# Second attention: scores by 32-row products, computed straight and transposed, through a ring of five banks

## The diff under test

In L2 the masked copies go: keys and queries are each copied four times, masked to one head of every batch (`by_head`), by ScalarE. A unit is now one product over 32 rows (one batch's rows) by 512 columns (four heads x 128). Every unit is computed twice: straight (queries in rows, for the maxima alone) and transposed (keys in rows). The negated maxima are brought into rows by a product with `neg_ident`, split into a high and a low bf16 part, and added to the transposed scores by one small bf16 product per head. ScalarE then exponentiates a whole unit at once, and the result goes straight to the products with the values and with ones, whose sums are inverted as exp(-ln). A mixed set holds two straight units of group j+1 and two transposed units of group j; the scores' units rotate through five PSUM banks. The additions to X are done once per group. In L1 the PReLU of the values leaves GpSimd; from the third half on, PReLU is two ScalarE activations and one VectorE operation.

```diff
-    kz = at(G * HEADS, J, T)
-    by_query = at(3, HALF)
-    softmax = at(3, 4, HEADS)
+    by_head = at(2, HEADS, N)
+    prob2 = at(3 * G, HALF)
+    RING2 = 5
+    PARTS2 = ((0, 0), (1, 0), (1, 1))
+    def bank2(unit):
+        return (unit + 2) % RING2
 # TensorE
-    nc.tensor.matmul(bank, CB("identb"), CB("mask_above")...)
-    for h in range(HEADS):
-        nc.tensor.matmul(bank[:, h * P:(h + 1) * P], q[:, j, 0:P], kz[:, g * HEADS + h, j, 0:P], ...)
...
-    for i in range(4):
-        nc.tensor.matmul(ps[:, 3 + v % 3, ...], by_query[:, v % 3, ...], W("ident"), is_transpose=True, ...)
+    def masks2(part, units, mask):
+        for unit in units:
+            if unit >= RING2:
+                drained, count = DRAINED2[unit - RING2]
+                pe.wait_ge(s[drained], count)
...
+            if part != 1:
+                nc.tensor.matmul(ps[:, bank2(unit), :], CB("identb"), CB(mask)...to_broadcast([P, HEADS, P]), ...)
+    def scores2(j, part, g):
+        nc.tensor.matmul(ps[:, bank2(...), :], q2[rows, j, qt * P:(qt + 1) * P], kh[rows, :, j, kt * P:(kt + 1) * P], ...)
+    def turned_scores2(j, part, g):
+        nc.tensor.matmul(ps[:, bank2(...), :], k2[rows, j, kt * P:(kt + 1) * P], qh[rows, :, j, qt * P:(qt + 1) * P], ...)
+    def offsets2(j, part, batches):
+        for h in range(HEADS):
+            for g in batches:
+                nc.tensor.matmul(ps[:, bank2(...), h * P:(h + 1) * P],
+                                 CB("own_row")[rows, i:i + 1].to_broadcast([C, P]), offset2[rows, :], ...)
+    def values2(j, part, batches):
+        for bank, weights2, done in ((6, None, s["den"]), (5, vt, s["pv"])):
+            for g in batches:
+                for h in range(HEADS):
+                    nc.tensor.matmul(ps[C * h:C * h + C, bank, c0:c0 + P], <ones32 or values>,
+                                     prob2[:, G * part + g, h * P:(h + 1) * P], ...)
+    for j in range(J - 1):
+        max_rows2(j)
+        mixed2(j, 0)
+        if j > 0:
+            values2(j - 1, 2, (0, 1))
+        mixed2(j, 1)
+        mixed2(j, 2)
+        values2(j, 0, (2, 3))
+        values2(j, 1, (2, 3))
+        if j > 0:
+            out2(j - 1)
+        mixed2(j, 3)
+        values2(j, 2, (2, 3))
+        mixed2(j, 4)
+        mixed2(j, 5)
+        values2(j, 0, (0, 1))
+        values2(j, 1, (0, 1))
+    # then the twelve transposed units of the last group, and what is left of the values
 # ScalarE
-    for h in range(heads):
-        nc.scalar.activation(by_query[...], ps[...], ACT.Exp, bias=..., scale=HD ** -0.5, accum_out=...)
-    nc.scalar.activation(prob6[:, v % 6, :], ps[:, 3 + v % 3, :], ACT.Copy)
+    nc.scalar.activation(prob2[:, G * part + g, :], ps[:, bank2(...), :], ACT.Exp, scale=HD ** -0.5)
 # VectorE
-    nc.vector.tensor_tensor(rows, rows, softmax[:, v % 3, 3, 0:heads]...to_broadcast(...), ALU.mult)
+    nc.vector.reduce_max(max2[:, part, g, :], ps[:, bank2(...), :]..., AX)
+    nc.vector.tensor_tensor(halves(oat)[1 - pair], halves(den)[1 - pair], ps[:, 5, :], ALU.mult)
 # L1
-    nc.gpsimd.tensor_scalar(out1, biased, 0.0, W("L1_aa"), ALU.min, ALU.mult)
-    nc.gpsimd.tensor_scalar(positive, biased, 0.0, None, ALU.max)
-    nc.gpsimd.tensor_tensor(out1, out1, positive, ALU.add)
+    nc.scalar.activation(halves(pm[:, i, :])[h], ps[:, bank, :], ACT.Identity, bias=slopes[:, i, 1:2], scale=...)
+    nc.scalar.activation(halves(pr[:, i, :])[h], ps[:, bank, :], ACT.Relu, bias=bias1)
+    nc.vector.scalar_tensor_tensor(out1, biased, slopes[:, i, 0:1], out1, ALU.mult, ALU.add)
```

More of the change, by code:

```diff
@@ L212, in hybrid_block, with count_s2, count_t2, unit_s2 @@
         qrs = at(N)
-        kz = at(G * HEADS, J, T)
-        by_query = at(3, HALF)
-        softmax = at(3, 4, HEADS)
+        by_head = at(2, HEADS, N)
+        prob2 = at(3 * G, HALF)
+        max2 = at(3, G, HEADS)
+        max_copies = at(P)
+        high2 = at(P // 2).bitcast(BF16)
+        offset2 = at(P // 2).bitcast(BF16)
+        RING2 = 5
+        PARTS2 = ((0, 0), (1, 0), (1, 1))
+        def count_s2(j, part, g):
+            if j == 0:
+                return G * part + g
+            return 3 * G * j + 6 * (g // 2) + 2 * part + g % 2
+        def count_t2(j, part, g):
+            if j == J - 1:
+                return 3 * G * j + G * part + ORDER_T.index(g)
+            return 3 * G * j + 6 * (1 - g // 2) + 2 * part + g % 2
+        def unit_s2(j, part, g):
+            if j == 0:
+                return G * part + g
+            return 3 * G + 6 * G * (j - 1) + G * (3 * (g // 2) + part) + g % 2
+        def unit_t2(j, part, g):
+            if j == J - 1:
+                return 3 * G + 6 * G * j + G * part + ORDER_T.index(g)
+            return 3 * G + 6 * G * j + G * (3 * (1 - g // 2) + part) + 2 + g % 2
+        def bank2(unit):
+            return (unit + 2) % RING2
+        DRAINED2 = {unit_s2(j, part, g): ("L2 max", count_s2(j, part, g) + 1) for j in range(J) for part in range(3) for g in range(G)}
+        DRAINED2.update({unit_t2(j, part, g): ("L2 exp", count_t2(j, part, g) + 1)
+                         for j in range(J) for part in range(3) for g in range(G)})
+        assert sorted(DRAINED2) == list(range(6 * B))
         nm = W("L1_waT").bitcast(BF16).rearrange("p (a b) -> p a b", a=2)
@@ L665, in max_rows1 @@
                                               W("neg_ident"), start=True, stop=True, skip_group_check=True)
-                mm.then_inc(s["L1 max rows"], 1)
+                mm.then_inc(s["max rows"], 1)
             def offsets1(j):
-                pe.wait_ge(s["L1 offsets"], j + 1)
+                pe.wait_ge(s["offsets"], j + 1)
                 for g in ORDER_T:
@@ L744, in _ @@
             pe.wait_ge(s["L2 weights"], 1)
[L745 to L754, removed]
@@ new lines, in _ @@
+            for h, to in enumerate(((2, 3, 4, 0), (6, 7, 1, 5))):
+                pe.wait_ge(s["normalised"], 3 + h)
+                for bank, w in zip(to, (wqkv[:, 1, :], wrot[:, 1, :], wqkv[:, 0, :], wrot[:, 0, :])):
+                    mm = nc.tensor.matmul(ps[:, bank, :], w, halves(xn)[h], start=True, stop=True)
+                    if bank in (3, 0, 7, 5):
+                        mm.then_inc(s["L2 proj"], 1)
+            q2, k2 = (qk[:, i, :].rearrange("p (j t) -> p j t", j=J) for i in range(2))
@@ new lines, in _ @@
+            qh, kh = (by_head[:, i].rearrange("p h (j t) -> p h j t", j=J) for i in range(2))
+            def masks2(part, units, mask):
[3 more added lines that the diff above has]
+                        pe.wait_ge(s[drained], count)
+                    if unit == 4:
+                        pe.wait_ge(s["L2 rotated"], 4)
+                    if part != 1:
+                        nc.tensor.matmul(ps[:, bank2(unit), :], CB("identb"), CB(mask).unsqueeze(1).to_broadcast([P, HEADS, P]),
+                                         start=True, stop=False, skip_group_check=True)
@@ new lines, in offsets2 @@
+            def offsets2(j, part, batches):
+                pe.wait_ge(s["offsets"], J + j + 1)
+                qt = PARTS2[part][0]
+                for h in range(HEADS):
+                    for g in batches:
+                        rows, i = slice(C * g, C * (g + 1)), qt * HEADS + h
+                        mm = nc.tensor.matmul(ps[:, bank2(unit_t2(j, part, g)), h * P:(h + 1) * P],
+                                              CB("own_row")[rows, i:i + 1].to_broadcast([C, P]), offset2[rows, :],
+                                              start=False, stop=(h == HEADS - 1), skip_group_check=True)
+                        if h == HEADS - 1:
+                            mm.then_inc(s["L2 scores T"], 1)
@@ new lines, in max_rows2 @@
+            def max_rows2(j):
+                pe.wait_ge(s["L2 max copies"], j + 1)
+                if j >= 2:
+                    pe.wait_ge(s["L2 added"], j - 1)
+                nc.tensor.matmul(ps[:, 7, 0:P], max_copies, W("neg_ident"), start=True, stop=True, skip_group_check=True)\
+                    .then_inc(s["max rows"], 1)
+            def values2(j, part, batches):
+                own = 2 * j + (0 if batches[0] == 2 else 1)
+                last = own == 2 * J - 1
+                if part == 0 and own > 0 and not last:
+                    pe.wait_ge(s["attended"], J + own)
+                for g in batches:
+                    pe.wait_ge(s["L2 exp"], count_t2(j, part, g) + 1)
+                (qt, kt) = PARTS2[part]
+                for bank, weights2, done in ((4 if last else 6, None, s["den"]), (3 if last else 5, vt, s["pv"])):
+                    for g in batches:
+                        for h in range(HEADS):
+                            c0 = g % 2 * T + qt * P
+                            mm = nc.tensor.matmul(ps[C * h:C * h + C, bank, c0:c0 + P],
+                                                  W("ones32") if weights2 is None else weights2[:, j * TT + kt, C * g:C * g + C],
+                                                  prob2[:, G * part + g, h * P:(h + 1) * P],
```

(163 more changed lines are left out.)

204 lines of the change are left out of this document (49 added, 155 removed).

## The computation

```python
# L1: attention over 256 tokens; queries, keys and values are 1x1 convolutions with PReLU
# L2, per batch, S=256 tokens, DIM=32, 4 heads of 8:
q = proj(wq, A_q, B_q); k = proj(wk, A_k, B_k); v = proj(wv, A_v, B_v)
q, k = rope(q), rope(k)
scores = einsum('bhqd,bhkd->bhqk', q, k) / sqrt(8)
scores = where(causal, -inf, scores)
attn = softmax(scores)
out = einsum('bhqk,bhkd->bhqd', attn, v)   # -> (B, S, 32)
t = t + out @ wo.T
```

## The kernel as it stood

| | before |
|---|---|
| time, median of 3 | 677.87 us |
| profiled execution, its time / its span | 674.66 us / 672.8 us |
| TensorE busy | 490.6 us (73%) |
| ScalarE busy | 311.8 us (46%) |
| VectorE busy | 290.6 us (43%) |
| GpSimd busy | 15.9 us (2%) |
| chain that ended last | PE 62%, ACT 16%, DVE 11%, issue 7% |
| L1 attention | about 160 to 193 us of the span |
| L2, from its first projection to the last addition to X | 199.72 to 327.95 us |

### Its profile

One profiled execution on the slowest core, in us unless ns is written; L12 is line 12 of the kernel. 1 busy time (PEld: TensorE's weight loads), 2 busy tenths in 40 slices (PEclk: granted clock), 3 DMA queues, 4 the chain that ended last, 5 costly groups with the idle time before them and its releaser, 6 DMA issues.

```text
span 672.8 us, 11027 instructions
## 1 busy us (share of the span) xinstructions
PE 490.6 (73%) x4118; PEld 264.9 (39%) x4122; DVE 290.6 (43%) x714; ACT 311.8 (46%) x1041; POOL 15.9 (2%) x15
## 2 busy tenths in 40 slices
PE   5566666668876899999846666666578899899534
PEld 3222222224433676666323333333323554355211
DVE  1322222226527788888450000000037895577543
ACT  3333333334445777777423333333365455745411
POOL 0000000002200000000000000000030000000000
PEclk9555555558799899999965555555587999989976
DMA  5000000000000000000000000000031110000000
GB/s 198 1 1 1 1 0 1 1 0 1 2 1 0 1 1 1 1 2 1 0 1 0 1 0 1 1 0 1 0 68 38 38 25 2 1 1 2 1 11 33
DMA packets 8383, 7.49 MB, mean 11 GB/s; under 512 B 3202, under 2 KB 8066, under 8 KB 8196
## 3 DMA queue, kind: packets, MB, share of 16 engines
q1 hardware_dynamic: 8324, 6.70, 3.3%
HBM read 4.99 MB, written 0.52 MB: 8 GB/s over the span
## 4 chain that ended last, share of the span: by engine, by line
PE 62%; ACT 16%; DVE 11%; issue 7%; POOL 1%; DMA 1%; SPq 1%; DVEq 1%; ACTq 0%
PE ps L374 17%; ACT arena L395 11%; PE ps L332 4%; PE ps L341 4%; PE ps L998 2%; PE ps L791 2%; PE ps L961 2%; PE ps L774 2%; PE ps L778 2%; PE ps L350 2%; PE ps L977 2%; DVE arena L1571 2%; PE ps L965 2%; PE ps L805 2%; DVE arena L1580 2%
## 5 line engine op out<-in xcount | busy, mean ns | idle before, releaser
L374 PE MATMUL ps<-arena,wsb 16*16 16x16 f32 (+1 forms) x1024 | 131.3, 206 | 103.8 <-ACT arena L395 102.9
L395 ACT ACTIVATE arena<-ps 16x16 f32<-16x16 f32 (+1 forms) x512 | 96.0, 188 | 183.6 <-PE ps L374 183.6
L374 PEld LDWEIGHTS ps<-arena,wsb 16*16 16x16 f32 (+1 forms) x1024 | 76.5, 118 | 192.5 <-ACT arena L395 184.6
L1236 ACT ACTIVATE arena<-ps,arena 128x128 f32<-128x128 f32 (+1 forms) x128 | 52.3, 417 | 29.0 <-DVE arena L1572 28.9
L404 DVE TENSOR_TENSOR X<-X,ps 128x128 f32<-128x128 f32 x8 | 2.3, 288 | 137.5 <-PE ps L341 137.5
L1344 ACT ACTIVATE arena<-ps 128x512 f32<-128x512 f32 x72 | 40.9, 595 | 28.2 <-PE ps L965 25.8
L1720 DVE TENSOR_TENSOR arena<-arena,ps 128x512 f32<-128x512 f32 x64 | 42.0, 682 | 18.9 <-ACT arena L1344 15.1
L1571 DVE TENSOR_REDUCE arena<-ps 128x2 f32<-128x512 f32 (+1 forms) x48 | 33.0, 688 | 16.3 <-PE ps L774 8.8
L791 PE MATMUL ps<-wsb,arena 128*128 128x128 f32 x192 | 30.8, 284 | 11.6 <-DVE arena L1580 11.5
L778 PE MATMUL ps<-arena 128*128 128x256 f32 x128 | 35.1, 398 | 0.0
L1580 DVE TENSOR_TENSOR arena<-arena 128x512 f32<-128x512 f32 x48 | 33.2, 692 | 1.6
(11 more groups left out here) (287 smaller groups left out, 771.3 us busy)
## 6 DMA issues: line engine op xcount, KB each, us to landing
wsb<-weights SPq DMA_DIRECT2D x1, 2061.5 KB, 9.2
arena<-w SPq DMA_DIRECT2D x20, 64.0 KB
arena<-xn SPq DMA_DIRECT2D x9, 128.0 KB, 2.6
wsb<-weights SPq DMA_DIRECT2D x1, 549.5 KB, 4.4
X<-x SPq DMA_DIRECT2D x1, 512.0 KB, 3.5
out<-arena SPq DMA_DIRECT2D x2, 256.0 KB, 2.3
arena<-w_biases SPq DMA_DIRECT2D x20, 17.0 KB
csb<-consts SPq DMA_DIRECT2D x1, 128.0 KB, 9.1
```

Of the source, the lines that this page charges most:

```text
L374: nc.tensor.matmul(step_columns(k, rows, r), w_state, states[0:rows, :, :, t].rearrange("p g j -> p (g j)"), start=False, stop=True, skip_ ...
L395: nc.scalar.activation(states[0:rows, :, :, t + 1].rearrange("p g j -> p (g j)"), step_columns(t // STEP_BANK, rows, t % STEP_BANK), func) ...
L1236: ins = nc.scalar.activation(by_query[:, u % 3, h * width:(h + 1) * width], ps[:, u % 3, h * width:(h + 1) * width], ACT.Exp, bias=softmax ...
```

## On the chip

Change in run time: -4.5%.

The kernel after takes 646.12 us (median of 4 runs, 643.96 to 653.41), the kernel before 678.17 us (median of 4, 677.34 to 678.67): ratio 0.9547, 95% interval 0.9468 to 0.9627. The gain was forecast, but the time lies 9 us under the range of 655 to 671 us, and the gain by these medians, 32.1 us, is twice the 15.4 us that were forecast.

The account below looks back on a forecast made before the run. TensorE was taken to bound L2's loop. Three groups at 23 us, prologue 22 and last group 22 gain 15 us in L2; L1 gains 1, issue gaps cost 0.5: 677.9 - 15.4 = 662.5 us, range 655 to 671.

Parts of the forecast that it names:

- The sum for the second attention: L2: prologue about 22 us, three groups 69, last group about 22; ends near 313 in place of 328, 15 us gained.
- TensorE bounds L2's loop: so TensorE's work per group sets the time.: L2's loop before: TensorE busy 9.26 to 9.63 of 10 us sets the time, 27 us per group of twelve units.
- The same sentence of the kernel after, on which the sum was built.: L2's new loop: TensorE's work per group sets the time; ScalarE and VectorE, about 10 and 11.5 us per group, have slack.
- 19 us of TensorE work per group.: L2's new loop: score waves 5.4 us, masks 3.5, value and ones products 6.5, offsets 2.5, plus output and maxima rows.
- 4 us per group waiting for the ring of five banks.: L2's new loop: between sets without values, TensorE waits for two maxima and an exponential; 4 us added, 23 per group.
- Prologue 22 us, rest 22 us.: L2's start (rotation, head copies, twelve maxima, value projection) about 22 us; last group with exposed inversion and output about 22.
- 1 us for the first attention.: L1: losing its GpSimd waits gains 1 us.
- 0.5 us given back for issue gaps, and nothing for the rest of the program.: Whole kernel: 0.5 us given back for issue gaps; no gain counted outside L2 and L1.
- The rival: the ring chains every set through maxima and exponential, the clock halves, 684 us.: L2's mixed sets: TensorE idle time halves the granted clock, a group takes 30 us, about 684 us; slower had 0.09.

## Looking back

### Why the gain came, and why the prediction was right in direction and wrong in size

**Main cause.** The second attention took 105.9 us in place of 128.2; that is 22.3 of the 30.3 us by which the profiled span is shorter. Its loop took 6.60 us per batch before and takes 5.1 us now. The new loop is paced by TensorE: per group of four batches it has about 18.0 us of work and 2.5 us of waits, and 14 us of added TensorE work made the stage 14.0 us longer. The old loop took 26.4 us per group, and it was paced by a closed chain through TensorE and VectorE, with the next chain, through ScalarE, less than 2% shorter. Three runs of the old kernel show that less work for TensorE, for VectorE or for both is worth little there: with half of the transposes left out a batch took 6.53 us, with VectorE's multiplication left out 6.48 us, with both left out 6.48 us, and in all three the chain of waits ran through ScalarE's exponentials. The change took work out of every one of these chains: the transposes (TensorE), the multiplication (VectorE), and the accumulator readings, the short exponentials and the copies out of PSUM (ScalarE). That ScalarE's share was the needed third is what the chains point to; it is argued and not shown, as ScalarE's work alone was not taken away in a run.

**Which step failed.** The sum for the second attention, which came out 7.4 us too long. Its loop was put at 69 us and took 62.6, since the waits for the ring of banks were put at 4 us per group and were 2.5, and the work at 19 us and was 18.0; and what follows the loop was put at 22 us and took 17.8. Apart from the sum, its reason for the old loop's pace was wrong too. Each is taken up below.

**"TensorE bounds L2's loop: so TensorE's work per group sets the time."** Wrong of the kernel before. It rested on TensorE's busy share, 9.26 to 9.63 of 10 us. With half of the transposes out, that share fell to 8.5 to 8.8 and the loop kept its pace. The chain of waits had the answer: each batch's 6.60 us held 1.65 us of VectorE, behind which TensorE's next products waited, though other products filled most of that time and TensorE sat idle for only about 0.4 us of it. By the Trainium skill (Perfetto Trace Analysis, Identifying the Most-Contended Engine), the busy share of the products is no good measure of how near a kernel is to TensorE's limit; this case agrees, as a share above 9 of 10 stood beside a loop that did not follow TensorE's work.

**The same sentence of the kernel after, on which the sum was built.** Right in the main. 14 us of added TensorE work lengthened the stage by 14.0 us; 25.7 us of added VectorE and ScalarE work lengthened it by 4.6 us. So the forecast came out on the right side although its account of the old loop was wrong: the sum was made of the new loop's work alone and set against a measured time, and this part is no merit of the account.

**19 us of TensorE work per group.** Nearly right: it was about 18.0 us, what a group's 20.47 us leave when the 2.5 us of waits below are taken off. Its terms from the timeline, as estimates: products with the values and the ones 5.3 us (twelve times 0.44) where 6.5 were forecast, offsets 1.9 (six times 0.32) for 2.5, the six waves over 32 rows 5.8 (0.97 each) for 5.4, the masks 3.8 (four times 0.96) for 3.5, outputs and maxima rows 0.9 for 1. Four products over 32 rows ran side by side, as the forecast had taken from the first attention. By the Trainium skill (TensorEngine Tiling, Theoretical Speedup), a dimension of at most 32 can go up to four times as fast; the trace agrees that four go at once: the four 32-row products over 512 columns of a set start within 0.02 us of each other, and the next kind of product follows 0.97 us after the first (254.65 to 255.62 us).

**4 us per group waiting for the ring of five banks.** The mechanism is there, the size was off: about 2.5 us. The first half of a steady group in the timeline (TensorE, kernel after; start, length, and in brackets the idle time before it):

```profile
263.86 1.03 PE L789 MATMUL ps<-csb 128*128 128x512 bf16 x4
264.82 0.70 PE L795 MATMUL ps<-arena 32*128 32x512 f32 x2
...
266.58 0.62 PE L838 MATMUL ps<-arena,vt 128*32 128x128 f32 x16
267.52 0.70 PE L795 MATMUL ps<-arena 32*128 32x512 f32 x2 [0.33 <-ACT arena L1339]
...
268.82 0.39 PE L789 MATMUL ps<-csb 128*128 128x512 bf16 x1
269.40 0.39 PE L789 MATMUL ps<-csb 128*128 128x512 bf16 x1 [0.19 <-DVE arena L1689]
270.00 0.60 PE L789 MATMUL ps<-csb 128*128 128x512 bf16 x2 [0.21 <-DVE arena L1689]
270.54 0.70 PE L795 MATMUL ps<-arena 32*128 32x512 f32 x2
```

Four masks with free banks take 0.96 us to the next products (263.86 to 264.82); where they wait for the two maxima one by one they take 1.72 us (268.82 to 270.54), 0.76 more. After the value products, 0.44 us apart when nothing waits, the next set comes 0.94 us later (266.58 to 267.52), 0.50 more, for an exponential. That is 1.26 us, and it stands twice in a group, which makes the 2.5 us. The idle times in brackets alone add up to 0.73 us in each half; they are short of it, since the ends of the products in the trace are modelled. Work and waits together made the three groups 62.6 us in place of 69; the first of them was 1.2 us longer than the other two.

**Prologue 22 us, rest 22 us.** They were 25.5 and 17.8 us. The prologue was undersized, partly for the clock: while VectorE rotated and took maxima, TensorE idled 4.47 us, the granted clock in 205.9 to 215.9 us was 0.66, between the levels of 1.2 and 2.4 GHz, and the sixteen records of the value projection took 3.78 us where the kernel before had 2.05. The rest was oversized by 4.2 us. It had been taken as exposed, but from 285.9 to 295.9 us TensorE was busy 8.6 us and ScalarE 7.3: the last group's products and exponentials overlap. L2 in all: 105.9 us, forecast 113.3 (22, 69 and 22 make 113; the end near 313 us and the 15.4 us rest on 113.3).

**1 us for the first attention.** It was 2.7 us, shown by putting its old PReLU back with the new second attention: it then ended 2.7 us later, from the same start. In the kernel before GpSimd's three operations took 4.8 us for a half (163.11 to 167.92 us), and TensorE waited for them before turning the values.

**0.5 us given back for issue gaps, and nothing for the rest of the program.** The unchanged layers behind L2 took 340.7 us in the profile of the kernel after and 344.9 in that before. A gap of this size comes without any change of code: three other kernels with the new second attention had 341.8, 343.1 and 345.4 us there. So these 4.2 us are taken as luck of the profiled run; with one profile of the kernel before, an effect of the change on them can't be ruled out. One place is seen: in a later layer, 165 to 195 us behind the end of L2, the granted clock was 0.84 and 0.88 before and 0.99 and 1.00 after. Another unpriced term was the start of L2: its first projections now wait for one half of the normalised input and come 1.1 us sooner.

By these terms: 7.4 us from L2, 1.7 from the first attention, 1.1 from the earlier first projections, 4.2 behind L2, 0.5 from the issue gaps make up the 14.9 us by which the two profiled spans differ more than was forecast (30.3 against 15.4 us). Without the 4.2 us the time would be about 652 us by this estimate (677.9 less 26.1), still under the range.

**The rival: the ring chains every set through maxima and exponential, the clock halves, 684 us.** It did not happen. The waits were about 2.5 us in a group's 20.47, and the granted clock stood at 1.00 from 226 us to the end of the stage; it fell, to 0.66 and 0.83 per 10 us, only between 206 and 226 us, at the start of the stage.

### What to carry to other kernels

A loop over several engines can be paced by a closed chain through them, and a busy share above 90% doesn't name it: here TensorE was busy for 93 to 96% of the time, and less work for it changed a batch by 0.07 us of 6.60. Follow one period in the chain of waits, and ask how much shorter the next chain is before pricing the removal of one link. In this loop the next chain was less than 2% shorter, so that one link removed bought no more than that; what paid was a change that shortened all of them. When the new loop keeps one engine fed, its time can be summed from that engine's instructions, as measured in a stage of the same kernel that already has their form: here this gave 19 us of work for a measured 18.0, and the waits were the weaker guess, 4 us for 2.5.

### What the runs showed of the hardware

Added waves of 32-column products cost TensorE exactly their issue: 0.44 us per eight products of 128 columns, 32 times, made 14.0 us. One VectorE operation, the second of the PReLU on 512 columns, took 1.06 us in the kernel before while GpSimd was busy (from 168.24 us), and 0.69 us at 158.21 and 159.34, before GpSimd started. But the one at 169.73 us took 0.69 too, with GpSimd busy all through it (the times of GpSimd are rough), so GpSimd being busy is not enough to explain it; the cause stays open. And leaving out half of the transposes of the old loop let TensorE's busy share drop by 0.7 to 0.8 of 10 us and gained 0.07 us per batch of 6.60.
